# K/V of four tiles computed in the first routing tile; a busy TensorE and other engines' copies in the set-up

**Profile.** The page is one execution under the profiler, slowest core; times in us unless marked ns, Lnnn a source line. Parts: engine busy times, 40 slices in busy tenths (PEclk is TensorE's granted clock), DMA queues, the critical chain, the costliest instruction groups (busy, mean ns, idle before and its releaser), DMA issues.

```text
span 707.0 us, 11529 instructions
## 1 busy us (share of the span) xinstructions
PE 655.4 (93%) x3896; PEld 536.1 (76%) x3896; DVE 596.8 (84%) x783; ACT 432.2 (61%) x1079; POOL 536.7 (76%) x498
## 2 busy tenths in 40 slices
PE   5799999973799999999999999989999999999996
PEld 2456556533688888877888888868888899999995
DVE  4999999889999999999899999998999351676763
ACT  4677677662777777876677777856766633233321
POOL 2889989997868888988888889898888625435343
PEclk9999999975899999999999999999999999999999
DMA  5777688562548777777887777768877868999992
GB/s 154 246 246 235 204 281 256 188 214 81 171 157 238 239 238 238 224 236 201 241 247 241 239 239 223 224 207 232 230 227 228 270 178 268 323 313 300 320 275 34
DMA packets 97072, 160.96 MB, mean 228 GB/s; under 512 B 8171, under 2 KB 74486, under 8 KB 97014
## 3 DMA queue, kind: packets, MB, share of 16 engines
q1 hardware_dynamic: 84150, 142.91, 60.4%
q0 software_dynamic: 12288, 16.79, 13.1%
q10 hardware_dynamic: 576, 0.52, 0.2%
HBM read 126.63 MB, written 33.55 MB: 227 GB/s over the span
## 4 chain that ended last, share of the span: by engine, by line
PE 67%; DMA 9%; issue 7%; DVE 7%; POOL 5%; ACT 3%; POOLq 0%; SPq 0%; DVEq 0%
PE bank L1103 20%; PE bank L1086 19%; DMA out_dram<-ys,ids 8%; PE bank L1015 6%; PE bank L1035 4%; PE bank L1130 4%; PE bank L987 3%; PE bank L1120 3%; DVE prod_v L475 2%; PE bank L1074 2%; DVE co L477 1%; PE bank L1047 1%; PE bank L1018 1%; POOL prod_p L330 1%; POOL out_dram L398 1%
## 5 line engine op out<-in xcount | busy, mean ns | idle before, releaser
L1086 PE MATMUL bank<-xin,w1in 128*128 128x256 f32 x1536 | 204.5, 290 | 8.8 <-DVE xin L642 5.4
L1086 PEld LDWEIGHTS bank<-xin,w1in 128*128 128x128 f32 x1536 | 193.4, 196 | 10.3 <-issue 9.8
L1103 PE MATMUL bank<-w2s,hT 128*128 128x256 f32 x768 | 175.4, 382 | 0.0
L398 POOL DMA_INDIRECT out_dram<-ys,ids x64 | 104.5, 1633 | 75.9 <-ACT ys L824 57.7
L1103 PEld LDWEIGHTS bank<-w2s,hT 128*128 128x128 f32 x768 | 142.4, 190 | 17.7
L810 ACT ACTIVATE hT<-bank 128x512 f32<-128x512 f32 x128 | 76.2, 598 | 112.2 <-PE bank L1086 100.1
L477 DVE TENSOR_REDUCE co<-prod_v 128x208 f32<-128x3328 f32 (+2 forms) x32 | 109.7, 3428 | 1.1
L475 DVE TENSOR_TENSOR prod_v<-bank,Ex 128x3328 f32<-128x3328 f32 (+2 forms) x32 | 109.6, 3423 | 0.1
L330 POOL TENSOR_TENSOR prod_p<-kvs,q 128x1024 f32<-128x1024 f32 (+2 forms) x32 | 89.7, 2802 | 15.8 <-ACT q L778 10.4
L384 POOL DMA_INDIRECT xg<-xn_scratch,ids x64 | 65.4, 1021 | 32.2 <-issue 16.7
L338 POOL TENSOR_TENSOR tree_a<-prod_p 128x512 f32<-128x512 f32 (+2 forms) x64 | 85.9, 1342 | 4.7
(11 more groups left out here) (143 smaller groups left out, 1120.3 us busy)
## 6 DMA issues: line engine op xcount, KB each, us to landing
w1in<-w_parts SPq DMA_DIRECT2D x128, 512.0 KB
w2s<-in_L_ffn_w_dram SPq DMA_DIRECT2D x32, 1024.0 KB
w_parts<-w1s SPq DMA_DIRECT2D x32, 512.0 KB, 3.2
w1raw<-in_L_ffn_w_dram SPq DMA_DIRECT2D x32, 256.0 KB, 4.4
ct<-in_ctx_dram SPq DMA_DIRECT2D x32, 128.0 KB
xt<-in_x_dram SPq DMA_DIRECT2D x32, 128.0 KB
out_dram<-x SPq DMA_DIRECT2D x32, 128.0 KB
xn_scratch<-xn SPq DMA_DIRECT2D x32, 128.0 KB
```

The lines of the kernel that those rows point to most:

```text
L398: pool.indirect_dma_start(out=out_rows[:, :], out_offset=bass.IndirectOffsetOnAxis(ap=ids[:, g % 2, p * E + e:p * E + e + 1], axis=0), in_ ...
L1086: ins = pe.matmul(HB[k % 2][:, D * f:D * (f + 1)], w1in[:, k, w, c, P * f:P * (f + 1)].bitcast(f32r), xin[:, n % 2, x_, c, :], start=(m == ...
L1103: ins = pe.matmul(dst, hT[:, n % 2, f, cols], w2s[:, n % 2, f, :], start=(f == 0), stop=(f == FC - 1))
```

**Timings so far.**

| what | value |
|---|---|
| time, median of 3 | 709.1 us (707.91 to 709.65) |
| the profiled execution's own time | 708.93 us |
| its span in the profile | 707.0 us |
| mean granted TensorE clock | 0.974 |
| TensorE busy | 655.4 us (93%) |
| VectorE busy | 596.8 us (84%) |
| GpSimd busy | 536.7 us (76%) |
| ScalarE busy | 432.2 us (61%) |
| chain that ended last | PE 67%, DMA 9%, issue 7%, DVE 7%, POOL 5%, ACT 3% |

**Reference program.**

```python
def block(x, ctx, g_xattn, g_ffn):                       # x, ctx: (16, 256, 256) fp32
    # attention of each token over its 16 heads, not over other tokens
    q  = layernorm(x).reshape(B, S, 16, 16)
    kv = (ctx @ W_kv.T + b_kv).reshape(B, S, 16, 16, 2)  # W_kv: (512, 256)
    k, v = kv[..., 0], kv[..., 1]
    attn = softmax(einsum("bshd,bstd->bsht", q, k) / 4)
    o = einsum("bsht,bstd->bshd", attn, v).reshape(B, S, 256) @ W_out.T + b_out
    x = x + tanh(g_xattn) * o
    # expert choice: 8 experts, each takes the 64 best tokens of each batch row
    y = layernorm(x)
    probs = softmax(y @ gate_w.T)
    g, m = top_k(probs.transpose(0, 2, 1), 64)
    h = gelu(y[batch, m] @ w1)                           # w1: (8, 256, 1024)
    return x.at[batch, m].add(tanh(g_ffn) * g * (h @ w2))  # w2: (8, 1024, 256)
```

**Change tried.** Three things change.

- The context of tiles 14, 16, 23 and 30 is loaded in stage 6 into the room of the later `w2h0`. In stage 10, the first routing tile, which has no expert pair, TensorE transposes it and projects K/V into PSUM banks that are free there, and ScalarE copies the results into the room of the raw w1, where they stay. In the stages before these tiles TensorE neither transposes nor projects; ScalarE copies the kept K/V into the PSUM bank that VectorE reads, in place of the copy from PSUM to SBUF, and GpSimd reads the kept rows.
- TensorE makes 22 transposes of the identity before the first context transposes and 3 behind them.
- In the set-up the copies of the transposed W_kv go from ScalarE to VectorE, ahead of the split of the output bias. The scaling of that bias goes from VectorE to ScalarE. The first x tile is loaded by ScalarE's queue, the first context tile ahead of the gates, the first context copy comes before the gates' tanh and the x statistics, and an exp is run early.

```diff
     summed = lambda t: 0 < t < N0 - 1
+    AHEAD = (14, 16, 23, 30)
+    NA = len(AHEAD)
+    plain = [u for u in range(NT) if u not in AHEAD]
+    order = {u: j for j, u in enumerate(plain)}
     with_x = lambda t: t < N0 - 2
...
         w2h1, w1raw = sb_overlaid(("w2h1", [P, 2, FC, D], f32r), ("w1raw", [P, 2, Q, DC, FQ], fp32))
-        w2h0 = sb("w2h0", [P, FC, D], f32r)
+        w2h0, ahead = sb_overlaid(("w2h0", [P, FC, D], f32r), ("ahead", [P, FC, D], fp32))
+        ca, caT = ahead[:, 0:NA, :], ahead[:, NA:NA + 2, :]
+        kva = w1raw[:, :, :, :, :].rearrange("p a q c f -> p (a q) (c f)")
         w2h = [w2h0[:, :, :], w2h1[:, 0]]
...
             def load_c(t):
-                if t >= 2:
-                    sp.wait_ge(ctT_psum, t - 1)
-                sp.dma_start(ct[:, t % 2, :], c_t[t]).then_inc(c_loaded[t % 2], 16)
+                if t in AHEAD:
+                    return
+                j = order[t]
+                if j >= 2:
+                    sp.wait_ge(ctT_psum, j - 1)
+                sp.dma_start(ct[:, j % 2, :], c_t[t]).then_inc(c_loaded[j % 2], 16)
...
             sp.dma_start(bias_row[0:1, 2 * D:3 * D], b_out.rearrange("(o n) -> o n", o=1)).then_inc(setup_b, 16)
+            load_c(0)
             sp.dma_start(gates[:, 0:1], g_xattn.rearrange("(a n) -> a n", a=1).broadcast_to([P, 1])).then_inc(gates_loaded, 16)
             sp.dma_start(gates[:, 1:2], g_ffn.rearrange("(a n) -> a n", a=1).broadcast_to([P, 1])).then_inc(gates_loaded, 16)
-            load_c(0)
-            load_x(0)
             for a in range(DC):
...
                     load_c(s + 3)
+                if s == 6:
+                    for i, u in enumerate(AHEAD):
+                        sp.dma_start(ca[:, i, :], c_t[u]).then_inc(ca_loaded, 16)
                 if s == 5 or s == 7:
...
+            def kv_rows(t):
+                return kva[:, AHEAD.index(t), :] if t in AHEAD else kvs[:, t % 2, :]
+
             def scores(t):
...
                 qi = q[:, t % 2, :].rearrange("p (h d) -> p h d", d=DK)[:, hk:H, :]
-                Kv = kvs[:, t % 2, 0:D].rearrange("p (t d) -> p t d", d=DK)
+                Kv = kv_rows(t)[:, 0:D].rearrange("p (t d) -> p t d", d=DK)
                 pool.wait_ge(q_ready, t + 1)
...
             def values(t):
                 hc = heads(t)[1]
-                Vv = kvs[:, t % 2, D:2 * D].rearrange("p (d t) -> p d t", t=DK)
+                Vv = kv_rows(t)[:, D:2 * D].rearrange("p (d t) -> p d t", t=DK)
                 Ev = Ex[:, :].rearrange("p (h t) -> p h t", t=DK)[:, hc:H, :]
...
                 if half == 0:
-                    dve.wait_ge(kv_psum, t + 1)
+                    dve.wait_ge(kv_psum, order[t] + 1)
                     dve.wait_ge(q_ready, t + 1)
...
                 dve.tensor_copy(bias_row[0:1, D:2 * D].rearrange("o (d t) -> o t d", t=H)[:, hk * half:hk * (half + 1), :], src[:, 1]).then_inc(bias_rows, 1)
+            def take_wkvT(c):
+                dve.wait_ge(setup_t, c + 1)
+                src = bank[4 + 2 * c]
+                dve.tensor_copy(wkvT[:, c, 0:D], src[:, 0:D]).then_inc(wkvT_ready, 1)
+                dve.tensor_copy(wkvT[:, c, D:2 * D].rearrange("p (d t) -> p t d", t=H),
+                                src[:, D:2 * D].rearrange("p (t d) -> p t d", d=DK)).then_inc(wkvT_ready, 1)
+
             dve.wait_ge(bias_rows, 2)
...
                 if i == 1:
-                    dve.wait_ge(gates_tanh, 1)
-                    dve.tensor_scalar(bias_row[0:1, cols], bias_row[0:1, cols], tanh_g[0:1, 0:1], None, ALU.mult).then_inc(bias_rows, 1)
-                    dve.wait_ge(bias_rows, 3)
+                    for c in range(DC):
+                        take_wkvT(c)
+                    dve.wait_ge(out_bias_scaled, 1)
                 for k in range(3):
...
             def copy(dst, src, done):
...
+            def take_caT(i):
+                act.wait_ge(caT_psum, i + 1)
+                if i >= 2:
+                    act.wait_ge(kva_psum, i - 1)
+                copy(caT[:, i % 2, :], YB[:, 0:D], caT_ready)
+
+            def take_kva(i):
+                act.wait_ge(kva_psum, i + 1)
+                copy(kva[:, i, :], HB[i % 2][:, :], kva_ready)
+
             def take_ctT(t):
-                act.wait_ge(ctT_psum, t + 1)
+                if t in AHEAD:
+                    return
+                act.wait_ge(ctT_psum, order[t] + 1)
                 copy(ctT[:, :, :].rearrange("p c t -> p (c t)"), S0[:, 0:D], ctT_ready)
...
             def take_kv(t):
-                act.wait_ge(kv_psum, t + 1)
+                if t in AHEAD:
+                    act.wait_ge(kva_ready, NA)
+                    act.wait_ge(con_ready, t - 1)
+                    copy(KV[t % 2][:, :], kva[:, AHEAD.index(t), :], kvs_ready)
+                    return
+                act.wait_ge(kv_psum, order[t] + 1)
                 if summed(t):
...
                     act.dma_start(wrow[:, 2 * kv + a, :], rows[kv]).then_inc(setup_loaded, 16)
+            act.dma_start(xt[:, 0, :], x_t[0]).then_inc(x_loaded[0], 16)
+            act.wait_ge(eps_ready, 1)
+            act.activation(exp_warm[:, :], eps[:, :], ACT.Exp)
+            take_ctT(0)
             act.wait_ge(gates_loaded, 2 * 16)
             act.activation(tanh_g[:, :], gates[:, :], ACT.Tanh).then_inc(gates_tanh, 1)
-            act.wait_ge(eps_ready, 1)
+            act.wait_ge(setup_b, 3 * 16)
+            act.wait_ge(gates_tanh, 1)
+            act.activation(bias_row[0:1, 2 * D:3 * D], bias_row[0:1, 2 * D:3 * D], ACT.Copy, scale=tanh_g[0:1, 0:1]).then_inc(out_bias_scaled, 1)
             act.wait_ge(ve_set, 1)
             x_stats(0)
-            take_ctT(0)
-            for c in range(DC):
-                act.wait_ge(setup_t, c + 1)
-                src = bank[4 + 2 * c]
-                act.activation(wkvT[:, c, 0:D], src[:, 0:D], ACT.Copy)
-                act.activation(wkvT[:, c, D:2 * D].rearrange("p (d t) -> p t d", t=H),
-                               src[:, D:2 * D].rearrange("p (t d) -> p t d", d=DK), ACT.Copy).then_inc(setup_ev, 1)
             make_q(0)
...
                 act.activation(woT[:, c, :], src[:, 0:D], ACT.Copy, scale=tanh_g[:, 0:1])
-                act.activation(gwT[:, c, :], src[:, D:D + E], ACT.Copy).then_inc(setup_ev, 1)
+                act.activation(gwT[:, c, :], src[:, D:D + E], ACT.Copy).then_inc(rest_ready, 1)
             take_ctT(1)
...
                     make_xn(s - 2)
+                    if n < 0:
+                        take_caT(0)
+                        take_caT(1)
                     x_stats(s + 3)
...
                     take_xnT(s - 2)
+                    if n < 0:
+                        take_kva(0)
+                        take_caT(2)
+                        take_kva(1)
                     exponentials(s)
...
                         take_y(n - 1)
+                    if n < 0:
+                        take_kva(2)
+                        take_caT(3)
                     take_xh(n + 1)
+                    if n < 0:
+                        take_kva(3)
                     continue
...
             def ctx_transposes(t):
-                pe.wait_ge(c_loaded[t % 2], 16 * (t // 2) + 16)
+                if t in AHEAD:
+                    return
+                j = order[t]
+                pe.wait_ge(c_loaded[j % 2], 16 * (j // 2) + 16)
                 if 2 <= t <= N0:
...
                     pe.wait_ge(x2_ready, t - 2)
-                transposes(S0, ct[:, t % 2, :], DC).then_inc(ctT_psum, 1)
+                transposes(S0, ct[:, j % 2, :], DC).then_inc(ctT_psum, 1)
+
+            def ahead_transposes(i):
+                pe.wait_ge(ca_loaded, 16 * NA)
+                if i > 0:
+                    pe.wait_ge(caT_ready, i)
+                transposes(YB, ca[:, i, :], DC).then_inc(caT_psum, 1)
+
+            def ahead_kv(i):
+                pe.wait_ge(caT_ready, i + 1)
+                if i >= 2:
+                    pe.wait_ge(kva_ready, i - 1)
+                for c in range(DC):
+                    pe.matmul(HB[i % 2][:, :], caT[:, i % 2, P * c:P * (c + 1)], wkvT[:, c, :], start=(c == 0), stop=False)
+                pe.matmul(HB[i % 2][:, :], ones_b[:, :], bias_b[:, 0:2 * D], start=False, stop=True).then_inc(kva_psum, 1)
             def project_kv(t):
-                pe.wait_ge(ctT_ready, t + 1)
+                if t in AHEAD:
+                    return
+                pe.wait_ge(ctT_ready, order[t] + 1)
                 if 2 <= t < N0:
...
                     for c in range(DC):
-                        pe.wait_ge(setup_ev, c + 1)
+                        pe.wait_ge(wkvT_ready, 2 * c + 2)
                         ins = pe.matmul(KV[t][:, :], ctT[:, c, :], wkvT[:, c, :], start=False, stop=(c == DC - 1))
...
                     pe.wait_ge(xin_ready, n + 1)
+                if 4 * n + k < 2:
+                    pe.wait_ge(kva_ready, NA)
                 if 4 * n + k >= 2:
...
+            def warm_up(n):
+                for _ in range(n):
```

(22 more changed lines are left out.)

**Estimate beforehand.** VectorE bounds stages 0 to 9, token choice the first routing tile, TensorE the later stages, with VectorE a close second. Gains 8 + 0.5 + 2 = 10.5 us, discounted to 8, give 701.0 us, range 696.0 to 706.5.

**Outcome.** Change in run time: -1.2%.

| | before | after |
|---|---|---|
| time, median | 709.09 us (707.91 to 709.65, 4 runs) | 700.65 us (699.55 to 701.17, 4 runs) |
| ratio after to before | | 0.9884 (95%: 0.9868 to 0.9900) |
| span of the profiled execution | 707.0 us | 698.7 us |
| TensorE busy | 655.4 us | 660.8 us |

What follows compares the result with a forecast made beforehand.

Steps and rivals of the forecast that it cites:

- Eight microseconds from the four tiles: Stages before tiles 14, 16, 23, 30: 10.6 us leaves TensorE; VectorE catches up 0.83 us a stage; gain 8 us.
- TensorE paces every later stage: Stages after 0 to 9 and the first routing tile: TensorE, without a gap, sets the pace; VectorE waits only 0.83 us.
- Half a microsecond at the first routing tile: First routing tile: moved work keeps the clock up, first hidden product falls from 5.46 us towards 2.88; net 0.5 us.
- Two microseconds at the start: Start: kept-busy TensorE saves some 1.8 us on the first projection; net 2 us, carried through the VectorE stages.
- A discount of 2.5 us for the end: Sum of 10.5 us discounted to 8 for the end, where adding transfers pace the chain, and coupling between stages.
- The way to slower: First routing tile: four half-clock projections, 3.73 us each, delay the first hidden product by 6 us: 713 us; chance slower 0.07.

**Why the time fell by what was predicted, and where the terms were off.**

The prediction was 701.0 us; the change measured 700.65. The main mechanism was right, less work for TensorE where it is the limit, down to VectorE's pace; that the total came within half a microsecond is luck, as the terms below were not all right. The main cause is that TensorE no longer projects K/V of four tiles in the stages that it paces: with the same four tiles computed in the routing tile but not used the kernel was 1.8 us under before (706.30 us against 708.11), with them used 8.4 and 8.0 (700.65 against 709.09, 699.91 against 707.90). Leaving out the later work is worth about 6 us: 6.2 to 6.6 by these medians, 5.4 to 5.8 by the ratios (0.9966 against 0.9884 and 0.9890). These medians stem from different sets of runs, each held against runs of the kernel before on the same chip. The set-up is worth the rest: alone it took 706.36 us against 708.11 before, 1.8 us.

**Eight microseconds from the four tiles.** The prediction gave 4.2 us to tiles 14 and 16, 2.6 to tile 23 and 1.2 to tile 30. Measured it is about 6 in all, so this term of the sum was about 2 us too large. Tiles 14 and 16 gave 2.2 us where TensorE was kept busy in its gaps with and without them (704.96 against 702.78 us), and 3.2 where it wasn't (706.36 against 703.16). Tiles 23 and 30 gave 2.9 us (702.78 with two tiles ahead and the gaps filled, 699.91 with four). The bound that the prediction used was the right one in kind: VectorE needs 16.98 us a tile by itself, TensorE 17.65, so 10.6 us taken from TensorE cannot come out in full. A stage gains 0.67 us by it, the difference of the two, and not the 0.83 of VectorE's wait that the prediction counted. That VectorE is the limit without TensorE's excess is shown by its waits for TensorE, which are gone from 192 to 300 us after the change. Of the 4.0 us that the traces before and after part at tiles 12 to 18, only some 2.8 are this work: a kernel with no tile ahead was as far ahead at tile 14, because there TensorE was done with the first hidden product of stage 12 4.7 us earlier than before (190.81 against 195.47 us): it had the start's gain, and that product took 3.11 us in place of 4.33 at the low clock.

**TensorE paces every later stage.** This step was wrong as it stood. Before the change VectorE waited 0.66 to 0.83 us for TensorE's output projection at tiles 11, 13 to 17, 24 and 25, and 0.25 us at tile 30; the four steps from tile 19 to 23 ran at 16.98 us, with TensorE at work without a gap and on the chain of waits all the same. In those four steps TensorE uses up a lead that it has when it leaves the routing tile. Taking work from it lengthens the lead, and pays only from the tile on at which the lead would have run out. That is how tile 23, worth 0.5 us when the traces before and after are laid beside each other, can be worth 1.5 us in another pair (from tile 22 to 24 the changed kernel gained 0.55 us on the kernel before, two tiles with filled gaps lost 0.99 from tile 21): there the lead was shorter, since a hidden product had taken 4.60 us at the low clock in place of 3.11. At the last tile the normalised context came 0.1 us after GpSimd's share of it (done at 553.15 us, start at 553.24), so there GpSimd was the last to arrive.

**Half a microsecond at the first routing tile.** The first hidden product fell from 5.46 to 3.11 us, as predicted, and the last of the four projections did stand close before it (3.49 us at a clock that fell and rose). The prediction's net of 0.5 us is what the traces before and after have at tile 11 (0.6). The medians do not show it: with the four tiles made and not used the kernel took 706.30 us, with the set-up alone 706.36. In the trace with the unused tiles a later product took 5.46 us in place of the first one, and in the trace of the change the next one took 4.43: there the low clock was moved, not removed. In a second trace of the change no product of stages 11 and 12 met it (3.10 to 3.12 us).

**Two microseconds at the start.** Measured: 1.8 us by the medians, 2.9 in the trace of the change. As predicted, the first projection became fast (1.98 us, 3.73 before), and the query then became the last to arrive. That this is the clock is read from the durations: the granted clock reads 1.00 in both traces there, but the same projection of the next tile took 3.78 us in the trace of the change at a granted 0.50. The prediction gave the gain to the transposes first (1.8 us) and little to the rest. By the medians they are worth it: without the 25 transposes the kernel was 6.3 us under before (701.84 against 708.11), 1.7 to 2.1 less than with them. The traces say otherwise: without them tile 0 was still 2.2 us earlier than before, by the new order and VectorE's copies, and with them 2.9. How the start's gain divides stays open. The gain was carried whole through the ten VectorE stages: 2.91 us at tile 0, 2.94 at tile 9.

**A discount of 2.5 us for the end.** The prediction took 2.5 us off its sum of 10.5, for the end, where adding transfers pace the chain, and for coupling between stages. The end took nothing: the change is 8.21 us ahead at the last tile and 8.3 at the end of the span, although these transfers stand on the chain there. They start as much earlier as the work that feeds them: the first of them on the chain began at 616.63 us, 624.81 before. This discount and the term of the four tiles, about 2 us too large, cancelled.

**The way to slower.** The prediction feared that the four projections would run at half clock and hold up the first hidden product by 6 us. They did not run at half clock; three took 1.88 to 1.96 us and only the last 3.49. They nearly fitted into the gaps of the routing tile: the first hidden product began 2.06 us earlier than before (171.55 against 173.61) where the start had given 2.94, so it was held up by 0.9 us, and then took 2.35 us less.

The Trainium skill, "Perfetto Trace Analysis", section "Optimization Strategy", advises for kernels whose most-contended engine changes over time to interleave the regimes. The change does that, and the runs agree, with about 6 us for 10.6 us of work moved out of TensorE's regime into VectorE's.

Left open: what decides in which product of stages 11 and 12, or behind the second routing tile, the low clock falls. Of the 3.1 us by which the spans of two tiles with filled gaps and the changed kernel differ, 2.3 are there at the last tile; the other 0.8 arise behind it and weren't followed.

**What to carry to other kernels.**

Where two engines need almost the same time per stage, read the pace from an instruction that each stage has once, and compare it with each engine's own work: an engine without gaps, and even one on the chain of waits, may only be using up a lead. Work taken from it pays at the stage at which its lead would have ended, up to the other engine's pace. Before a gain from a held-up clock is counted, look at the next wait: the low clock may come back there.

**What the runs showed of the hardware.**

The same wait gave two clocks. In the kernel that made the four tiles' K/V and did not use them, TensorE had been idle for 3.06 us before the first hidden product of stage 12, and the product took 5.46 us; the same two numbers stand in the trace with tiles 14 and 16 ahead and no filling. In the second trace of the changed kernel it was idle for 3.06 us before the same product:

```profile
187.42 3.10 PE L1159 MATMUL bank<-xin,w1in 128*128 128x256 f32 x24 [3.06 <-DVE xin L659]
```

and that took 3.10 us, with the granted clock at 1.00 from 160 to 210 us. Products in which the level changed took 4.3 to 5.2 us: the one of 4.43 us in the trace of the change was granted 0.50 from 181 to 184 us and 1.00 from 185. The Trainium skill, "TensorE: Matmul & The Clock Gate", section "What's actually happening", knows two levels only, half and full rate; 5.46 and 3.11 us for one product, with the values between where the granted clock changed on the way, agree with that.

One set-up gave starts that differ: tile 0's context began between 27.98 and 29.52 us in seven profiled executions of kernels with the same first stage. A difference of a microsecond between two traces is therefore no more than the start's own spread of 1.5 us, and the sums of two traces have to be held against medians.
